# Grouped attention with 96-wide heads: packed head chunks, one batch of one group per step, weighted sum in hi/lo parts

### What is the reference?

```python
q = (latents @ Wq.T).reshape(b, q_len, H, HD)          # H, KV, HD = 16, 4, 96
k = (hidden @ Wk.T).reshape(b, s_len, KV, HD)          # hidden = context and latents, 320 rows
v = (hidden @ Wv.T).reshape(b, s_len, KV, HD)
...
scores = jnp.einsum('bkgqd,bksd->bkgqs', q, k) * scale
attn = jax.nn.softmax(scores.astype(jnp.float32), axis=-1).astype(q.dtype)
out = jnp.einsum('bkgqs,bksd->bkgqd', attn, v)
out = out.reshape(b, H, q_len, HD).transpose(0, 2, 1, 3).reshape(b, q_len, H * HD)
return out @ Wo.T
```

### What was edited?

Four heads of 96 are stored as three chunks of 128 rows: heads 0 to 2 with 96 rows each, and a third of head 3 (32 rows) in each chunk's rest; the host permutes the columns of Wq and the rows of Wo. A query projection is three 128-wide chunks of 256 columns per batch instead of four 96-wide heads of 512 columns per two batches. A step is one batch of one group (16 steps), and its output product contracts three chunks. The weighted sum takes two heads at once (512 columns) in hi/lo parts, so the values and the transposed probabilities are split as well. The two score banks are read as one by the maximum, the two transpose banks as one by the copy and the subtraction. The division moves from VectorE to GpSimd. The weights of the next group have a buffer of their own, the values of a group are split by ScalarE and GpSimd, and the loop over groups is written out.

```diff
-        self.score = [bank(f"score{i}") for i in range(RING)]
-        self.turn = [bank(f"turn{i}") for i in range(RING)]
+        several = lambda name, n: ctx.enter_context(nc.psum_tensor(name, [P, n, D], F32))
+        self.scores = several("scores", RING)
+        self.score = [self.scores[:, i, :] for i in range(RING)]
+        self.turns = several("turns", RING)
+        self.turn = [self.turns[:, i, :] for i in range(RING)]
...
-    UNITS = HG * B * QC
-    OUTS = UNITS // QC
-    HALVES = T // D
-    STEPS = HG * HALVES
-    PER_STEP = UNITS // STEPS
-
-    Q_STEPS = {c: ((c - HALVES) // HALVES, c % HALVES) for c in range(HALVES, STEPS)}
-    WO_STEPS = {1: 0, 2: 1, 4: 2, 5: 3}
-
-    HEAD = [("q", HG - 1, i) for i in range(HALVES)]
-    TAIL = [("k", b) for b in range(B)]
-    PROJ = HEAD + [("q", *Q_STEPS[c]) for c in sorted(Q_STEPS)] + TAIL + [("out", i) for i in range(TC)]
-    FIRST = [("v", i) for i in range(TC)] + [("vc", b) for b in range(B)] + [("k", b) for b in range(B)] \
-        + [("q", h, i) for h in range(HG - 1) for i in range(HALVES)]
+    STEPS = GROUPS * B
+    SCALE = float(DH) ** -0.5
+    PIECES = KC
+
+    FIRST = [("v", i) for i in range(TC)] + [("vc", b) for b in range(B)] \
+        + [("q", 0, c) for c in range(CHUNKS)] + [("k", 0)]
+    USES = list(FIRST)
+    for n in range(STEPS):
+        coming = n + 1 < STEPS
+        USES += [("q", n + 1, c) for c in range(CHUNKS) if coming] + [("k", n + 1)] * coming
+        USES += [("out", n - 1, i) for i in range(QC) if n]
+    USES += [("out", STEPS - 1, i) for i in range(QC)]
+
+
+    W_SLOTS = {(1, 2): 0, (1, 3): 1, (2, 0): 2, (2, 2): 3}
+    WO_SLOTS = {(0, 3): (0,), (1, 0): (1, 2)}
+    VALUE_SLOT = (2, 1)
...
-        w = Pair(nc, ctx, f"{name}_w", [P, KC, W + DH])
-        raw_o = sb("raw_o", [P, HG // 2, D])
-        raw_ctx = raw_o[:].rearrange("p h (k n) -> p (h k) n", n=B * CTX)[:, 0:KC, :]
-        wo = Pair(nc, ctx, f"{name}_wo", [DH, HG, D])
-        qT = Pair(nc, ctx, f"{name}_qT", [DH, HG, T])
-        kT = Pair(nc, ctx, f"{name}_kT", [DH, B, KEYS])
+        w = Pair(nc, ctx, f"{name}_w", [P, 2, KC, W + DH])
+        raw_o = sb("raw_o", [P, CHUNKS, D])
+        raw_ctx = raw_o[:].rearrange("p c (k n) -> p (c k) n", n=B * CTX)[:, 0:KC, :]
+        wo = Pair(nc, ctx, f"{name}_wo", [P, CHUNKS, D])
+        qT = Pair(nc, ctx, f"{name}_qT", [DH, 2, HG, SEQ])
+        kT = Pair(nc, ctx, f"{name}_kT", [DH, 2, KEYS])
         v = sb("v", [P, TC, W])
         vc = sb("vc", [CTX, B, W])
-        vg = sb("vg", [P, TC, DH])
-        vcg = sb("vcg", [CTX, B, DH])
+        vg = Pair(nc, ctx, f"{name}_vg", [P, 2, TC, DH])
+        vcg = Pair(nc, ctx, f"{name}_vcg", [CTX, 2, B, DH])
         probs = sb("probs", [P, 4, KEYS])
         core.h = probs[:].rearrange("p a k -> p (a k)")[:, 0:2 * D].rearrange("p (a d) -> p a d", a=2)
-        nmax = sb("nmax", [P, 4])
-        sums = sb("sums", [P, 4])
-        rsum = sb("rsum", [P, 4])
-        probsT = sb("probsT", [P, 2, len(KEY_CHUNKS), SEQ])
-        outT = Pair(nc, ctx, f"{name}_outT", [DH, HG, T])
+        nmax = sb("nmax", [P, 2, QC])
+        sums = sb("sums", [P, 2, QC])
+        rsum = sb("rsum", [P, 2, QC])
+        probsT = Pair(nc, ctx, f"{name}_probsT", [P, 2, NK, D])
+        outT = Pair(nc, ctx, f"{name}_outT", [P, CHUNKS, SEQ])
...
+                return [(bank[0:DH, 0:KEYS], tile[1][:, what[1] % 2, :])]
+            step, c = what[1:]
+            return [(bank[0:DH, 0:SEQ], tile[0][:, step % 2, c, :]),
+                    (bank[DH:P, 0:SEQ], tile[0][c * REST:(c + 1) * REST, step % 2, LAST, :])]
+
+        def out_places(half, bank, tile):
+
+            if half == 0:
+                return [(bank[0:DH, :].rearrange("p (h t) -> p h t", h=2), tile[0:DH, 0:2, :])]
+            return [(bank[0:DH, 0:SEQ], tile[0:DH, 2, :])] \
+                + [(bank[c * REST:(c + 1) * REST, SEQ:2 * SEQ], tile[DH:P, c, :]) for c in range(CHUNKS)]
+
+        def turned(j, tile):
+
+            at = slice(j % 2 * SEQ, (j % 2 + 1) * SEQ)
+            return tile[:, j // 2, :, at].rearrange("p c (q t) -> p q c t", q=QC)
+
+        turns = core.turns[:, :, 0:NK * P].rearrange("p q (c t) -> p q c t", t=P)
...
+                def divide(n, j):
+                    pool.wait_ge(rsum_ready, n * HG + j + 1)
+                    for qc in range(QC):
+                        row = probs[:, j % 2 * QC + qc, :]
+                        pool.tensor_scalar(row, row, rsum[:, j % 2, qc:qc + 1], None, ALU.mult)\
+                            .then_inc(probs_ready, 1)
...
+                def maxima(n, j):
+                    dve.wait_ge(score_ready, n * HG + j + 1)
+                    dve.tensor_reduce(nmax[:, j % 2, :], core.scores[:, :, 0:KEYS], AX.X, ALU.max, negate=True)\
+                        .then_inc(max_ready, 1)
+
+                def reciprocals(n, j):
+                    dve.wait_ge(exps_ready, (n * HG + j + 1) * QC)
+                    dve.reciprocal(rsum[:, j % 2, :], sums[:, j % 2, :]).then_inc(rsum_ready, 1)
+
+                def turned_lo(n, j):
+                    dve.wait_ge(probsT_hi_ready, n * HG + j + 1)
+                    dve.tensor_tensor(turned(j, probsT.lo), turns, turned(j, probsT.hi[:].bitcast(F32)), ALU.subtract)\
+                        .then_inc(probsT_ready, 1)
+
+                def out_lo(n, half):
+                    dve.wait_ge(out_hi_ready, n * 2 + half + 1)
+                    his = out_places(half, core.outp[half], outT.hi)
+                    los = out_places(half, core.outp[half], outT.lo)
+                    for (src, hi), (_, lo) in zip(his, los):
                         ins = dve.tensor_tensor(lo, src, hi.bitcast(F32), ALU.subtract)
+                    ins.then_inc(out_ready, 1)
...
+                    maxima(n, 0)
+                    if n:
+                        out_lo(n - 1, 0)
+                    if coming:
+                        pair_lo(("q", n + 1, 0))
+                    reciprocals(n, 0)
+                    if n:
+                        turned_lo(n - 1, LAST)
+                    maxima(n, 1)
+                    if coming:
+                        pair_lo(("q", n + 1, 1))
+                        pair_lo(("q", n + 1, 2))
+                    reciprocals(n, 1)
+                    turned_lo(n, 0)
+                    if n:
+                        out_lo(n - 1, 1)
+                    maxima(n, 2)
+                    if coming:
+                        pair_lo(("k", n + 1))
+                    reciprocals(n, 2)
+                    turned_lo(n, 1)
+                    maxima(n, 3)
+                    if n:
+                        add_out(n - 1, 0)
+                        add_out(n - 1, 1)
+                    reciprocals(n, 3)
+                    turned_lo(n, 2)
...
+                def exps(n, j):
+                    act.wait_ge(max_ready, n * HG + j + 1)
+                    for qc in range(QC):
+                        act.activation(probs[:, j % 2 * QC + qc, :], core.score[qc][:, 0:KEYS], ACT.Exp,
+                                       bias=nmax[:, j % 2, qc:qc + 1],
+                                       accum_out=sums[:, j % 2, qc:qc + 1]).then_inc(exps_ready, 1)
+
+                def turned_hi(n, j):
+                    act.wait_ge(turn_ready, n * HG + j + 1)
+                    if n and j % 2 == 0:
+                        act.wait_ge(outp_ready, (n - 1) * 2 + j // 2 + 1)
+                    act.copy(turned(j, probsT.hi), turns).then_inc(probsT_hi_ready, 1)
...
+                        exps(n, j)
+                        if j == 0 and coming:
+                            pair_hi(("q", n + 1, 0))
+                        if j == 1 and coming:
+                            pair_hi(("q", n + 1, 2))
+                        if j == 2 and coming:
+                            pair_hi(("k", n + 1))
+                        if n * HG + j:
+                            turned_hi(*((n, j - 1) if j else (n - 1, LAST)))
+                        if (b, j) in WO_SLOTS:
+                            for c in WO_SLOTS[b, j]:
+                                split_wo(g, c)
+                        if g + 1 < GROUPS and (b, j) in W_SLOTS:
+                            split_w(g + 1, W_SLOTS[b, j])
+                        if g + 1 < GROUPS and (b, j) == VALUE_SLOT:
+                            split_values(g + 1)
+                        if j == 0 and coming:
+                            pair_hi(("q", n + 1, 1))
+                        if j == 1 and n:
+                            out_hi(n - 1, 1)
+                        if j == 3:
+                            out_hi(n, 0)
...
+                            at = slice(b * KEYS, b * KEYS + SEQ)
+                            cols = slice(what[2] * P, (what[2] + 1) * P)
+                            last = product(pe, bank[:, 0:SEQ], w.hi[:, r, j, cols], w.lo[:, r, j, cols],
+                                           hT.hi[:, j, at], hT.lo[:, j, at], **flags)
...
-                def weigh(k, u):
```

(174 more changed lines are left out.)

323 lines of the change are left out of this document (95 added, 228 removed).

### What does the profiler show before the change?

How to read it: one execution, slowest core, us unless ns; L and a number is a source line. 1 busy time by engine, 2 the same in 40 slices (tenths; PEclk the granted TensorE clock), 3 DMA queues, 4 the chain that set the end, 5 groups by cost and what they waited for, 6 DMA issues and landing times. The chain is left out here.

```text
span 2667.4 us, 41086 instructions
## 1 busy us (share of the span) xinstructions
PE 2517.1 (94%) x13940; PEld 2072.5 (78%) x13940; DVE 1474.0 (55%) x3118; ACT 1105.6 (41%) x2759; POOL 769.1 (29%) x793
## 2 busy tenths in 40 slices
PE   7999999999999999799999988997999799999997
PEld 5888888888888888588878876875788576776765
DVE  5666666666666666566666664223244635445454
ACT  4444444444444444554444432002155426335342
POOL 6333333333333332244344312215133201101002
PEclk9999999999999999899999998997899899999998
DMA  4111111111111100211111002106600000000001
GB/s 129 37 38 37 37 37 37 37 38 38 38 38 38 39 10 9 73 56 48 40 55 39 16 1 80 47 0 142 103 0 0 30 27 28 6 21 13 7 7 54
DMA packets 82229, 101.97 MB, mean 38 GB/s; under 512 B 8672, under 2 KB 57952, under 8 KB 82144
## 3 DMA queue, kind: packets, MB, share of 16 engines
q1 hardware_dynamic: 82144, 100.86, 13.5%
HBM read 92.45 MB, written 8.39 MB: 38 GB/s over the span
## 5 line engine op out<-in xcount | busy, mean ns | idle before, releaser
L103 PE MATMUL proj<-self_w_lo,self_hT_hi 128*128 128x512 f32 (+1 forms) x1024 | 352.8, 344 | 0.0
L105 PE MATMUL proj<-self_w_hi,self_hT_hi 128*128 128x512 f32 (+1 forms) x1024 | 345.8, 338 | 0.0
L104 PE MATMUL proj<-self_w_hi,self_hT_lo 128*128 128x512 f32 (+1 forms) x1024 | 345.3, 337 | 0.0
L388 POOL TENSOR_TENSOR self_ms<-self_ss,self_epsilon 128x4 f32<-128x4 f32 x128 | 69.1, 540 | 545.3 <-DVE self_ss L461 541.2
L104 PEld LDWEIGHTS proj<-self_w_hi,self_hT_lo 128*128 128x128 f32 x1024 | 194.7, 190 | 24.0
L103 PEld LDWEIGHTS proj<-self_w_lo,self_hT_hi 128*128 128x128 f32 x1024 | 194.8, 190 | 23.7
L105 PEld LDWEIGHTS proj<-self_w_hi,self_hT_hi 128*128 128x128 f32 x1024 | 194.4, 190 | 21.4
L539 ACT ACTIVATE self_sq<-self_tok 128x512 f32<-128x512 f32 x128 | 80.8, 631 | 290.0 <-DVE self_tok L454 290.0
L550 ACT ACTIVATE self_probs<-score,self_nmax 128x256 f32<-128x256 f32 x256 | 121.6, 475 | 187.9 <-DVE self_nmax L470 187.9
L600 PE MATMUL score<-self_kT,self_qT 128*128 128x256 f32 x512 | 150.4, 381 | 3.6 <-ACT self_probs L550 2.8
L454 DVE TENSOR_TENSOR self_tok<-proj,self_bias 128x512 f32<-128x512 f32 x128 | 88.1, 688 | 110.7 <-PE proj L105 110.7
(11 more groups left out here) (339 smaller groups left out, 6670.2 us busy)
## 6 DMA issues: line engine op xcount, KB each, us to landing
self_raw<-in_L_attn_Wq_dram SPq DMA_DIRECT2D x16, 512.0 KB, 3.8
self_raw<-in_L_attn_Wk_dram SPq DMA_DIRECT2D x16, 512.0 KB, 4.8
self_raw<-in_L_attn_Wv_dram SPq DMA_DIRECT2D x16, 512.0 KB, 6.2
self_raw_o<-in_L_attn_Wo_dram SPq DMA_DIRECT2D x16, 512.0 KB, 6.8
context_raw_q<-in_L_xattn_q_dram SPq DMA_DIRECT2D x8, 1024.0 KB, 5.4
context_raw_o<-in_L_xattn_o_dram SPq DMA_DIRECT2D x8, 1024.0 KB, 5.3
experts_raw<-in_L_experts_dram SPq DMA_DIRECT2D x8, 1024.0 KB, 5.4
latent_raw<-in_L_xattn_q_dram SPq DMA_DIRECT2D x4, 768.0 KB, 5.0
```

Of the source, the lines that this page charges most:

```text
L103: pe.matmul(out, a_hi, b_lo, start=start, stop=False)
L104: pe.matmul(out, a_lo, b_hi, start=False, stop=False)
L105: return pe.matmul(out, a_hi, b_hi, start=False, stop=stop)
```

### What were the times without the change?

| what | value |
| --- | --- |
| median time of 3 runs (lowest to highest) | 2664.22 us (2663.32 to 2664.4) |
| profiled execution's own time; its span | 2669.26 us; 2667.4 us |
| TensorE (PE) busy over the span | 2517.1 us (94%) |
| VectorE (DVE), ScalarE (ACT), GpSimd (POOL) busy | 55%, 41%, 29% |
| fifth stage: first scores, last output product start | 2190.0 us, 2595.1 us |
| ScalarE's read of the sum after each exponential | 193 ns (median) |
| VectorE maximum of 128 x 320 | 483 ns (mean) |
| VectorE subtraction, ScalarE copy of 96 x 256 out of a bank | 421 ns, 368 ns (median) |
| GpSimd subtraction of 128 x 480 | 1209 ns (mean) |

### What did the forecast say?

The prediction took TensorE to bound the fifth stage: about 75 us less work there, minus 20 us of waits in the steps and 4 us for filling and draining, net about 51 us, gives 2613 us, range 2590 to 2638.

### Did it help?

Change in run time: -2.2%.

The changed kernel takes 2603.51 us (median of 4 runs, 2600.72 to 2609.38), the kernel before 2663.99 us. The ratio is 0.9776 with a 95% interval of 0.9758 to 0.9794: 60 us less.

The account below looks back on a forecast made before the run.

Parts of the forecast that it names:

- TensorE is the limit, before and after: Fifth stage: TensorE 97.35 of 100 us busy, VectorE and ScalarE under half; some 21 us for each of 16 steps.
- Packing the queries: Fifth stage, query projections on TensorE: 384 products of 512 columns become 576 of 256, 88 to 69 us, saves 19.
- Packing the output: Fifth stage, output products on TensorE: 288 instead of 384, saves 22 us.
- The weighted sum: 34 us less: Fifth stage: 64 plain float32 sums, 100 us, become 32 pairs of nine 0.23 us products, 66 us.
- Scores and transposes keep their price: Fifth stage, TensorE: scores and transposes, like keys, stay as they were, so no saving from them.
- 20 us of waits in the steps, 4 us at the ends: Fifth stage, losses: 1 to 1.5 us per step, 20 in all, plus 4 us for filling and draining.
- the second output part: Each step: four copies and four subtractions, over 3 us in a row, hold back the next maximum; 1 to 1.5 us allowed.
- the 24 us: Fifth stage, losses set against the savings: 20 us of waits in the steps and 4 us for filling and draining.
- The rival, that the in-order queues hold each head at 6.7 us: Fifth stage: heads take 6.7 us instead of 5.2, 64 lose 96 us, about 2685 us; chance of slower 0.05.
- where I had forecast 51: Whole fifth stage: net saving of about 51 us, after allowances for waits and for filling and draining.
- the 75 forecast: Fifth stage, TensorE's work: about 75 us less, summed from queries 19, weighted sum 34 and output 22.

### Why the time came out near the forecast, and which steps missed

The main cause of the 60 us: TensorE was the limit before and stayed it, and it got less work. One group's work fell from 106.5 us to 87.1 us, with TensorE busy for 103.9 of the one and 86.4 of the other. The strongest evidence is the reverse: with the hi/lo parts of the weighted sum taken out again, VectorE lost 14.5 of 55.3 us in four steps, and the kernel was still slower by 10 us (2613.2 against 2603.5), as TensorE's sum of a pair of heads grew from 2.43 to 2.84 us. And with zero rows in the values, which left the other engines' work as it was and took 2.4 us in four steps off TensorE, those steps took 2.2 us less. No run undid the new order of the work or the joined banks by themselves.

The forecast was 2613 us with a range of 2590 to 2638; measured were 2603.5. Step by step:

- **TensorE is the limit, before and after.** Right. In the steady step of 21.76 us it is busy for 21.6; I had put the step at 21.
- **Packing the queries: 384 products of 512 columns become 576 of 256, 19 us less.** Right in the trace, 22.7 to 18.0 us per group. The products of 256 columns start 0.12 us apart with full weights of 128 x 128. With the packing of the queries alone undone the kernel took 2636.8 us: a step grew by 1.25 us for twelve more products, near the 1.4 us that the distance between starts gives, and by 1.1 us for a wait on a bank that the additional hand-over brought.
- **Packing the output: 288 products instead of 384, 22 us less.** Right, 22.5 to 17.2 us per group. No run undid this one by itself.
- **The weighted sum: 34 us less.** Mis-sized: it gave 23 us. I took nine times the distance between equal products. Its third chunk has 64 rows, and around it the starts lie 0.31 to 0.33 us apart instead of 0.23, on both sides: 0.27 us in each sum. The first product, behind transposes, costs 0.08 us more. With that chunk filled up to 128 rows by zeros the sum took 2.15 us and the kernel 2595.8 us, 8 us less than the changed one. The Trainium skill, "TensorEngine Tiling (Array Packing)", Key Properties, says that changing the tiling mode drains TensorE. The same page of the Trainium skill lists, under Available Configurations, 64 rows as a mode of its own. If the short chunk runs in that mode, the trace agrees with the rule, at about 0.2 us for each change of mode (0.10 and 0.08 us on the way in, 0.09 and 0.10 on the way out).
- **Scores and transposes keep their price.** Missed: scores gave 10 us and transposes took 5. The scores follow their neighbours. In the kernel before, 29 of the 32 scores of a group stood behind transposes and took 0.52 us and more, against 0.44 behind a projection; in the changed kernel none does, and half of them stand behind the 64-row chunk and pay 0.1 us for it (0.98 us for six products instead of 0.88). For the transposes I tried the changeovers between fp32r products and plain float32 transposes as the cause; with twice as many of them per head the kernel took 2600.7 us, not 2614. The first product behind transposes costs 0.08 us more, but transposes in threes are cheaper than in sixes by as much. Why six transposes (0.57 to 0.71 us) cost more than twice three (0.25 to 0.30) stays open.
- **20 us of waits in the steps, 4 us at the ends.** Both terms missed. The 14 steps between the first and the last hold almost no waits (0.6 us in four of them), although the second output part does hold back the next maximum: the other TensorE work in between covers it. The ends cost far more than 4 us. The first step takes 20.5 us for about 15 us of work, the second 23.2 instead of 21.8, and the last stretch 37.5 us for some 23 us of work: together about 22 us, 12.6 of them waits and the rest the halved clock (0.50 from 2182 to 2192 us, about 2499 to 2502 and 2520 to 2530). By these absolute losses the 24 us come out about right, by luck. But the forecast was of a difference, and the kernel before had losses of this kind too, as the sum below shows.
- **The old kernel's own waits** were not in my sum. There TensorE stood idle for 2.0 to 3.1 us in each group, 2.15 of 2.6 us within a group's first 12 us. In the changed kernel, with the output of a step inside the next, four steps hold 0.6 us of waits, 8 us less for four groups; that the output's block at a group's end was the cause is my reading, and no run shows it. The old kernel's third group also lost 2.8 us to a halved clock, which came within such waits (columns: us; busy us of PE, PEld, DVE, ACT, POOL; granted clock; DMA):

```profile
2403.22:2512.55 109.33, 107.07 (x530) 79.76 (x529) 49.64 (x134) 48.05 (x164) 9.85 (x8) 0.97 0.03 8
```

- **The rival, that the in-order queues hold each head at 6.7 us** (2685 us), did not come true; a head takes 5.44 us in the steady steps. GpSimd's division took 1.085 us each, 2.17 us per head, a price that I didn't have; with the division back on VectorE the kernel took 2603.6 us, the same. It lies in the slack.

The whole stage, added up from both timelines from its first normalization to the next stage's, gave 58.6 us where I had forecast 51. TensorE's work by the distance between starts fell from 455.1 to 392.6 us, and its waits rose from 22.6 to 26.6 us. Of that work 20.5 us ran at the halved clock before and 33.5 us after, which costs an estimated 6.5 us more (half of the difference). So at the full clock the work fell by about 69 us and not by the 75 forecast, since the weighted sum gave 11 us less and scores with transposes only some 5 more; and the new losses were about 10 us (4 of waits, 6.5 of the clock) and not 24. The second error is the larger one: what the new kernel loses at its ends, the old one lost in part as well. The 5 us by which the changed stage also began earlier most likely belong to the profiled execution of the kernel before, which took 2669.3 us against a median of 2664.

### What carries over to other kernels?

Where one engine is busy for 97% of a stage, price a rewrite by the distance between starts in its timeline. Count the other engines only where their load, or a hand-over with too little other work in front of its answer, makes the first one wait. Price each product in the neighbourhood where it will stand: here a chunk of 64 rows amid 128 cost its changes too, and zero rows were cheaper. A pipeline that covers its waits in the steady steps pays for them at both ends, once per stage, and here mostly together with a lower clock; count the same losses of the old kernel against them. And a few microseconds between two profiled executions can be the clock of those executions: compare each with its kernel's median first.

### What did the runs show of the hardware that I had not expected?

- Contracting 64 rows amid products of 128 and 96 rows costs more than contracting 128: nine products of 512 columns took 2.43 us with the short chunk, 2.15 us with zeros in it.
- TensorE's granted clock fell to its lower level (1.2 GHz of 2.4) within the last step: 0.50 from 2520 to 2525 us and 0.66 from 2525 to 2532. It fell 1 us behind a wait of 1.9 us, before the wait of 3.3 us; output products started 0.43 us apart instead of 0.23 until it rose again. With idle products in those waits it stayed at 1.00. The Trainium skill, "TensorE: Matmul & The Clock Gate", Part 1, says that the throttled clock is the default and that activity releases it; these two runs agree. The same shows in the first step, with 0.50 from 2185 to 2189 us: there it fell in a wait of 2.0 us.
- In plain float32 an instruction of 512 columns cost 0.47 us (2.84 us for six), twice the distance between starts of an fp32r product of the same width. A float32 matmul is two such instructions (three matmuls made six), so three fp32r products at 0.23 us cost a quarter less than it; with the 64-row chunk between them the nine took 2.43 us against 2.84.
- GpSimd divides 128 x 320 in 1.085 us, VectorE in 0.384 us.
